# Self-attention stage: weight loads moved into the cross-attention stage, loops written out, input copies left out, quantisation jobs respaced

## The diff under test

Tiles for the four attention weights are allocated ahead of the cross-attention stage, and their loads are issued on that stage's SyncE queue after the keys and values of its step n = 8. In the self-attention stage the projections read the input `xnT` in place of the copy `xu`, the loops of all engines are written out, and VectorE does one quantisation job at the end of each of the tiles 4 to 11, where it did up to two a tile in the tiles 12 to 15.

```diff
 def stage_cross_attention(...)
@@ sync
                 if n < NP:
                     keys(n)
                 vals(n - 2)
+                if n == 8:
+                    attention_weights(sp, a, ahead, sa_in)
+            sp.wait_ge(sa_in, 64)
...
+def attention_weights(sp, a, ahead, sem):
+
+    for name, src in (("wq", "sa_QT"), ("wk", "sa_KT"), ("wv", "sa_VT"), ("wo", "sa_OT")):
+        sp.dma_start(ahead[name][:], a[src].rearrange("(c p) f -> p c f", p=P)).then_inc(sem, 16)
...
 def stage_self_attention(...)
@@ sync
-            for dst, src in ((wq, "sa_QT"), (wk, "sa_KT"), (wv, "sa_VT")):
-                sp.dma_start(dst[:], a[src].rearrange("(c p) f -> p c f", p=P)).then_inc(m["w_in"], 16)
-            sp.dma_start(wo[:], a["sa_OT"].rearrange("(c p) d -> p c d", p=P)).then_inc(m["w_in"], 16)
...
-            with sp.Fori(0, NU // 2) as g:
-                for p in range(2):
-                    swap(g * 2 + p, p)
+            for u in range(NU):
+                swap(u, u % 2)
@@ tensor
-            pe.wait_ge(m["w_in"], 64)
...
-                    if n == 0:
-                        pe.wait_ge(m["xu_ready"], u + 1)
...
-                            mm = nc.tensor.matmul(bank[:, 0:UT], w[:, c, f * P:(f + 1) * P], xu[:, p, c, :], start=(c == 0), stop=(c == DC - 1))
+                            mm = nc.tensor.matmul(bank[:, 0:UT], w[:, c, f * P:(f + 1) * P], xnT[:, c, u * UT:(u + 1) * UT], start=(c == 0), stop=(c == DC - 1))
...
-            with pe.Fori(0, NU // 2 - 1) as g:
-                attend(g * 2, 0, True)
-                attend(g * 2 + 1, 1, True)
-            attend(NU - 2, 0, True)
-            attend(NU - 1, 1, False)
+            for u in range(NU):
+                attend(u, u % 2, u + 1 < NU)
...
@@ vector
-            def stage_x(u, p):
-                nc.vector.tensor_scalar(xu[:, p], xnT[:, :, bass.ds(u * UT, UT)], 1.0, None, ALU.mult).then_inc(m["xu_ready"], 1)
...
-            def next_job(unrolled):
-                if unrolled and jobs:
+            def next_job(i):
+                if i >= 4 and jobs:
+                    if i == 4:
+                        dve.wait_ge(w_ffn_in, 48)
                     jobs.pop(0)()
...
-                    if more and t == 0:
-                        stage_x(u + 1, 1 - p)
                     fill(0)
-                    next_job(unrolled)
                     fill(1)
...
                     nc.vector.tensor_tensor(X[:, i, :], ps[:, 4, 0:D], X[:, i, :], ALU.add).then_inc(m["o_used"], 1)
-                    next_job(unrolled)
-
-            stage_x(0, 0)
+                    next_job(i)
```

More of the change, by code:

```diff
@@ L1568, in _, with stage_cross_attention @@
                     nc.scalar.copy(xnT[:, :, bass.ds(i * P, P)], ps[:, p, 0:DC * P].rearrange("p (c t) -> p c t", c=DC)).then_inc(used, 1)
-def stage_cross_attention(nc, X, xnT, consts, a, kT_scr, v_scr):
+def stage_cross_attention(nc, X, xnT, consts, a, kT_scr, v_scr, ahead):
     with ExitStack() as ctx:
@@ L1611, in stage_cross_attention @@
         kT_in, v_in, pm_in = ([s.sem(f"{n}{p}") for p in range(2)] for n in ("kT_in", "v_in", "pm_in"))
+        sa_in = s.sem("sa_in")
         block = ctx.enter_context(nc.Block())
@@ L1939, in _, with stage_self_attention @@
             update(NT - 1)
-def stage_self_attention(nc, X, xnT, consts, a, w_ffn):
+def attention_weights(sp, a, ahead, sem):
+    for name, src in (("wq", "sa_QT"), ("wk", "sa_KT"), ("wv", "sa_VT"), ("wo", "sa_OT")):
+        sp.dma_start(ahead[name][:], a[src].rearrange("(c p) f -> p c f", p=P)).then_inc(sem, 16)
+def stage_self_attention(nc, X, xnT, consts, a, w_ffn, ahead):
     with ExitStack() as ctx:
@@ L1953, in stage_self_attention @@
         ident = consts[:, C_IDENT]
[L1954 to L1958, removed]
+        wq, wk, wv, wo = (ahead[n] for n in ("wq", "wk", "wv", "wo"))
         q = s.sb("q", [P, 2, HC, UT])
@@ L1968, in stage_self_attention @@
         ps = s.ps("ps", [P, 8, 512])
-        names = ("w_in dve_step spacer xu_ready projA_made projA_used projD_made projD_used s_made s_used max_sub exp_ready prob_ready "
+        names = ("dve_step spacer projA_made projA_used projD_made projD_used s_made s_used max_sub exp_ready prob_ready "
                  "pT_made pT_ready z_made zA_ready zD_ready o_made o_used v_ready").split()
@@ L2015, in project @@
                             w, f = (wq, n) if n < 8 else (wk, n - 8)
-                            mm = nc.tensor.matmul(bank[:, 0:UT], w[:, c, f * P:(f + 1) * P], xu[:, p, c, :], start=(c == 0), stop=(c == DC - 1))
+                            mm = nc.tensor.matmul(bank[:, 0:UT], w[:, c, f * P:(f + 1) * P], xnT[:, c, u * UT:(u + 1) * UT], start=(c == 0), stop=(c == DC - 1))
                         else:
                             t, half = (n - 16) // 2, (n - 16) % 2
-                            mm = nc.tensor.matmul(bank, xu[:, p, c, t * P:(t + 1) * P], wv[:, c, half * 512:(half + 1) * 512],
+                            mm = nc.tensor.matmul(bank, xnT[:, c, u * UT + t * P:u * UT + (t + 1) * P], wv[:, c, half * 512:(half + 1) * 512],
                                                   start=(c == 0), stop=(c == DC - 1))
@@ L2171, in normalise, with attend @@
                 nc.vector.tensor_tensor(prob[:], prob[:], mx[:].unsqueeze(2).to_broadcast([P, H, S]), ALU.mult).then_inc(m["prob_ready"], 1)
-            def attend(u, p, more, unrolled=False):
+            def attend(u, p, more):
                 for t in range(2):
@@ L2524, in build_program @@
         stage_feature_major(nc, X, mean_rstd, consts, xnT, "fm3")
-        stage_cross_attention(nc, X, xnT, consts, a, kT_scr, v_scr)
-        stage_ln(nc, X, mean_rstd, "ln4")
-        stage_feature_major(nc, X, mean_rstd, consts, xnT, "fm4")
         w_ffn = s.sb("w_ffn", [P, FFN_COLS])
-        stage_self_attention(nc, X, xnT, consts, a, w_ffn)
+        with ExitStack() as inner:
+            t = Scope(nc, inner, "ahead")
+            ahead = {n: t.sb(n, shape) for n, shape in (("wq", [P, DC, 1024]), ("wk", [P, DC, 1024]), ("wv", [P, DC, 1024]), ("wo", [P, 8, D]))}
+            stage_cross_attention(nc, X, xnT, consts, a, kT_scr, v_scr, ahead)
+            stage_ln(nc, X, mean_rstd, "ln4")
+            stage_feature_major(nc, X, mean_rstd, consts, xnT, "fm4")
+            stage_self_attention(nc, X, xnT, consts, a, w_ffn, ahead)
         wT = s.sb("ffn_wT", [P, DC, 12 * P])
```

## The program it belongs to

```python
def _L1_attn_ref(x, Q, K, V, O):        # one of the stages; x is (32, 64, 256) here
    q = jnp.einsum('nhm,btm->bnth', Q, x)     # 16 heads of 64
    k = jnp.einsum('nhm,btm->bnth', K, x)
    v = jnp.einsum('nhm,btm->bnth', V, x)
    scores = jnp.einsum('bnqh,bnkh->bnqk', q, k)
    ...
    masked = jnp.where(causal, scores, jnp.float32(-10000000000.0))
    attn = jax.nn.softmax(masked, axis=-1)
    z = jnp.einsum('bnqk,bnkh->bnqh', attn, v)
    z = jnp.transpose(z, (0, 2, 1, 3)).reshape(x.shape[0], s, -1)
    return jnp.einsum('ma,bqa->bqm', O, z)

def reference(...):
    ...
    x = x + _L1_attn_ref(_layernorm(x, axis=-1), L1_attn_Q, L1_attn_K, L1_attn_V, L1_attn_O)
    x = x + _L1_ffn_ref(_layernorm(x, axis=-1), L1_ffn_w_gate, L1_ffn_w_up, L1_ffn_w_down)
    return x
```

## Where the time went without the edit

| | |
|---|---|
| median of 3 runs | 1978.06 us (1973.38 to 1980.46) |
| profiled execution, own time | 1974.85 us |
| profiled execution, span | 1973.0 us |
| mean granted TensorE clock | 0.826 of full speed |
| TensorE matmuls busy | 1468.8 us (74%) |
| VectorE busy | 1059.1 us (54%) |
| ScalarE busy | 640.0 us (32%) |
| self-attention stage, first input copy to last quantisation job | 1308.26 to 1667.8 us of the span |

### Its profile

One profiled execution on the slowest core, in us unless ns is written; L12 is line 12 of the kernel. 1 busy time (PEld: TensorE's weight loads), 2 busy tenths in 40 slices (PEclk: granted clock), 3 DMA queues, 4 the chain that ended last, 5 costly groups with the idle time before them and its releaser, 6 DMA issues. The chain is left out here.

```text
span 1973.0 us, 33765 instructions
## 1 busy us (share of the span) xinstructions
PE 1468.8 (74%) x12983; PEld 1016.4 (52%) x12983; DVE 1059.1 (54%) x2288; ACT 640.0 (32%) x1316; POOL 397.4 (20%) x522
## 2 busy tenths in 40 slices
PE   5668988988649443899994999947899986594027
PEld 2345856757427333566662777626667765241003
DVE  4458569296570447111113888734554565545971
ACT  2252443434302110112112888712222222235340
POOL 0025217053040002233422455400000000002400
PEclk9879688697667555899995999958999999697559
DMA  8404222123202040134413233230111000000001
GB/s 307 159 0 107 67 44 97 34 54 119 44 15 94 31 149 11 49 98 131 132 18 100 85 90 92 69 133 22 23 40 24 21 22 22 1 0 0 0 0 43
DMA packets 126885, 125.60 MB, mean 64 GB/s; under 512 B 46225, under 2 KB 108065, under 8 KB 125730
## 3 DMA queue, kind: packets, MB, share of 16 engines
q1 hardware_dynamic: 100194, 91.28, 15.7%
q10 hardware_dynamic: 20416, 24.12, 3.6%
q0 software_dynamic: 6144, 8.39, 2.3%
HBM read 83.92 MB, written 31.46 MB: 58 GB/s over the span
## 5 line engine op out<-in xcount | busy, mean ns | idle before, releaser
L2412 POOL TENSOR_SCALAR ff_u<-ff_u 128x2048 f32<-128x2048 f32 x6 | 34.5, 5749 | 553.9 <-ACT ff_u L2385 553.9
L1761 ACT ACTIVATE ca_prob<-ca_lg,ca_mn 128x256 f32<-128x256 f32 x256 | 127.4, 500 | 27.6 <-DVE ca_mn L1873 26.8
L1448 PE MATMUL ex_ps_h<-ex_xiT,moe_w 128*128 128x512 f32 x256 | 113.7, 603 | 1.3 <-DVE ex_xiT L1492 1.3
L1459 PE MATMUL ex_ps_y<-moe_w,ex_hT 128*128 128x256 f32 x512 | 112.4, 380 | 0.9 <-ACT ex_hT L1480 0.9
L1459 PEld LDWEIGHTS ex_ps_y<-moe_w,ex_hT 128*128 128x128 f32 x512 | 96.6, 190 | 15.9 <-issue 2.9
L1480 ACT ACTIVATE ex_hT<-ex_ps_h,moe_b 128x512 f32<-128x512 f32 x64 | 44.0, 687 | 175.7 <-PE ex_ps_h L1448 175.7
L1873 DVE CUSTOM_DVE_ANT_0 ca_lg<-ca_ps,ca_amb 128x256 f32<-128x256 f32 x256 | 93.0, 415 | 8.8 <-PE ca_ps L1665 8.0
L2349 PE MATMUL ff_ps<-main_xnT,main_ffn_wT 128*128 x192 | 84.3, 602 | 6.1 <-DVE main_xnT L2449 6.1
L2339 PE MATMUL ff_ps<-main_consts,ff_col 128*1 128x128 f32 x5 | 1.8, 352 | 115.1 <-DVE ff_col L2425 115.1
L2016 PE MATMUL sa_ps<-sa_xu,sa_wq 128*128 128x256 f32 x256 | 63.9, 406 | 29.8 <-DVE sa_xu L2147 14.8
L1422 POOL DMA_INDIRECT moe_out_scr<-ex_yg,moe_idx_tab x32 | 50.4, 1575 | 162.3 <-DVE ex_yg L1510 157.4
(11 more groups left out here) (355 smaller groups left out, 3394.3 us busy)
## 6 DMA issues: line engine op xcount, KB each, us to landing
moe_w<-in_L_ffn_W_dram SPq DMA_DIRECT2D x16, 1024.0 KB, 8.1
xa_ctxT<-in_ctxT_dram SPq DMA_DIRECT2D x32, 256.0 KB, 4.8
xa_ctxN<-in_ctx_dram SPq DMA_DIRECT2D x16, 512.0 KB, 6.5
kT_scr<-dn_kT ACTq DMA_DIRECT2D x16, 512.0 KB, 4.2
v_scr<-dn_v ACTq DMA_DIRECT2D x16, 512.0 KB, 4.9
ca_kT<-kT_scr SPq DMA_DIRECT2D x32, 256.0 KB, 2.7
ca_v<-v_scr SPq DMA_DIRECT2D x32, 256.0 KB, 2.7
sa_vs<-sa_v SPq DMA_DIRECT2D x16, 512.0 KB, 5.3
```

The lines of the kernel that those rows point to most:

```text
L1448: mm = nc.tensor.matmul(ps_h[:, k % 4, :], w1[:, p, f, k * P:(k + 1) * P], xiT[:, p, f, :], start=(f == 0), stop=(f == DC - 1))
L1459: mm = nc.tensor.matmul(ps_y[:, c // 2, (c % 2) * D:(c % 2 + 1) * D], hT[:, k, c * P:(c + 1) * P], w2[:, p, k, :], start=(k == 0), stop=(k ...
L1761: nc.scalar.activation(prob[:, n % 2, j], lg[:, n % 2, j], ACT.Exp, bias=mn[:, n % 2, j:j + 1], scale=-1.0, accum_out=sums[:, n // 2 % 2, ...
```

## Measured

Faster: a run takes 1.0% less time than it did.

The changed kernel took 1956.96 us (median of 4 runs, 1955.86 to 1960.16), the kernel before 1979.26 us (median of 4, 1973.38 to 1981.89). The ratio is 0.9895, with a 95% interval of 0.9882 to 0.9907: 22 us less, where 30.5 were predicted. The profiled execution of the changed kernel has a span of 1954.0 us, 19.0 less than before, at a mean granted clock of 0.825 (0.826 before).

The account below looks back on a forecast made before the run. TensorE was taken to set the stage's pace, at about 39.5 us a unit. 12 + 7.6 + 6 + 1.5 + 8 - 3 - 1.5 = about 30.5 us off 1978.06 gave 1947.5 us, between 1938 and 1960.

Parts of the forecast that it names:

- the weights' wait: Start of self-attention: TensorE no longer waits for the last weight load and begins at about 1308.5, not 1320.8; 12 us off.
- keys delayed in cross attention: Cross attention: with the 4 MB of weights among its loads, a late key tile costs 1 to 2 us, once; 1.5 charged.
- the second unit's chunks: Self-attention, second unit: without the input copy its first chunks run under the first softmax, transposes start 7.6 us sooner.
- the six later copies: Self-attention, later units: six waits of TensorE for an input copy, 6.6 us together, go away; 6 us counted.
- the loop's turns: Self-attention loop: three turns at 0.3 to 0.6 us each go away once written out; 1.5 us off.
- the jobs at the end: Last two units of self-attention: quantisation jobs no longer delay chunks, logits and the stage's end; 8 us off.
- 3 us charged where they went: Tiles 4 to 11: jobs, one at a time, mostly fit under VectorE's waits; 3 us charged for delayed chunk evictions.
- The way to the other side: Self-attention: 64x64 matmul bursts, about 11 us a unit, 70% slower written out; 46 us over six units, 1993 us; slower 0.03.

## Looking back

### Why the prediction was right in its direction and its cause, and wrong in three sizes

The main cause of the 22 us is the wait for the weights. TensorE stood 14.1 us at the start of self-attention until 4 MB had landed; with the loads put back there alone, the kernel took 1967.6 us, 9.5 us of the gain lost by its ratio, and the stretch from the last inputs of self-attention being normalised to its first eviction went from 6.7 back to 19.2 us. The jobs at the end of the stage were as large a cost by the trace, 12.0 us, but most of it came back where the jobs went.

- **12 us for the weights' wait.** Right: 12.8 us between the two traces, 12.5 by undoing it.
- **1 to 2 us, in the sum 1.5, for keys delayed in cross attention.** Right in the traced execution: 1.5 us. The 4 MB went into the same queue ahead of a mask and keys that TensorE needed soon after; the keys went out 4 us late, landed 8.7 us after their issue in place of 2.5, and TensorE stood 1.2 us. In three variants with the same loads the wait was 2.1 to 3.0 us, the granted clock fell to half for 3.4 us behind it, and the cost was 3.8 to 4.7 us, so the size is partly luck. With the loads issued behind the last values that wait was gone, and the kernel took 1950.4 us. Cross attention as a whole was 4.6 us longer than before; the other 3.1 us lie ahead of the loads and in its last two tiles, where the granted clock was at half for longer, and no run puts them down to the change. The Trainium skill, "DMA: Bandwidth & Descriptors", section "Queues, rings and completion order", says that a DMA engine takes the descriptors of a ring in order; the trace agrees, as the keys landed 1.5 us behind the last weights.
- **7.6 us for the second unit's chunks, once their input copy is gone.** This size failed: 4.1 us between the traces, 3.9 when the copies alone were put back (2.6 in the trace that had TensorE's loop back as well, at a granted clock of 0.83 and not 0.77). The copy was the last wait before those chunks, but two more stood right behind it. TensorE writes chunks to two banks in turn, and the evictions of the first two stood in the order of ScalarE and VectorE behind the same softmax: TensorE waited 3.3 us for the one and 0.8 us for the other. With three evictions moved ahead of it, the stretch fell from 17.9 to 14.9 us and the transposes began as the softmax ended, which is what the prediction had assumed.
- **6 us for the six later copies, 1.5 us for the loop's turns.** Right in sum, taken before the jobs move: with the jobs at the end in both, the six unit boundaries were 8.0 us shorter without copies and loops. Put back into the changed kernel, the copies cost only 3.7 us there, 1.2 us at each of the two boundaries without a job and 0.33 at each of the four with one, since a job now holds VectorE at the place that the copy left. Of the turns little is seen: the two boundaries at which the loop turned were 0.26 us longer than the others, 0.5 us in all. With TensorE's loop put back (and the copies in both kernels) the stage differed by 0.4 us; written-out code has stops of its own, 0.98 to 1.34 us in each of the first four units, inside bursts of 64x64 matmuls. What the other engines' loops cost was not tried.
- **8 us for the jobs at the end, 3 us charged where they went.** Both sizes failed. With the jobs alone put back at the end, the end was 12.0 us longer and tiles 4 to 11 were 9.0 us shorter, of which 1.7 are stops of TensorE that fell differently in the two executions: 7.3 us where 3 were charged. The prediction let the jobs fit under VectorE's waits, but its waits of 2.2 us for a chunk lie later in the unit; at the place of the job VectorE had 1.2 us to spare, so each job of 2.55 us delayed an eviction, and with it TensorE, by 1.2 us, and each scale search cost 1.9 us. At the end, 2.5 us had been counted behind the last x update, and it was 4.9: TensorE waited 2.7 us longer for the last job, and then ran the next stage's first 36 transposes in 6.6 us at a granted clock of 0.61, where the changed kernel took 4.1 us at 1.00. The net is 3 us, or 4.7 without the stops, against the 5 predicted; that the net came close is luck, as the two errors cancel.
- **The way to the other side, bursts 70% slower from written-out code.** It did not come: 64 matmuls of the scores took 1.16 us in both kernels, and those of the product with v 2.10 us in both where no stop fell into them; a stop made that 3.4 to 3.6 us, in four bursts. No run shows the 70%, and its price was too high as well: the bursts are 6.5 us of a unit (two of 1.16 and two of 2.10 us), not 11.

From trace to trace the terms are 12.8 (weights) + 10.0 (copies and loops, with the stops of the written-out code) + 3.0 (jobs, net) - 1.5 (late keys) - 3.1 (the rest of cross attention) + 0.7 - 0.3 (an earlier start of cross attention, a longer first unit) = 21.6 us, which is the 21.5 us of the traces but for rounding, and near the 22 us of the runs. The 10.0 us are the difference between the kernel before and the one with the jobs alone put back, from the first logits to the next layer norm (332.2 and 322.2 us). They stand where 15.1 were predicted, and 3.5 of the missing 5.1 are the second unit's. The time came out inside the range that was given; the sum was 8.5 us too large, and by the traced execution about 3 us of that are the part of cross attention that no step of the prediction covers and no run puts down to the change.

### What to carry to other kernels

When a wait is removed, look at what the freed work needs next in the same order: an eviction standing behind the same long operation hid almost half of the gain here (4.1 us of 7.6 came), and moving it is part of the change. Undo values don't add up where two changes use the same gap: the later copies, with the loops, were worth 8.0 us with the jobs elsewhere, and 3.7 us with the jobs in it. A filler job is free only if it fits the idle time at its own place, before the next eviction that the pacing engine waits for; the sum of idle time over the unit doesn't tell. Filler behind a stage's last result costs more than its length where the next stage starts with matmuls, if the granted clock falls while TensorE waits (4.9 us for a job of 2.55). A bulk load moved out of a wait should go behind the small loads of its queue that are needed soon, not ahead of them.

### What the runs showed of the hardware

TensorE's instructions come in over a DMA queue of their own: 13 packets and 0.21 MB, so 16 KB each, from 1430 to 1600 us in the written-out kernel, and none in the two later turns of a loop of two units, when TensorE's loop alone was put back. In bursts of small matmuls (64 in 2.10 us) TensorE stopped for 0.98 to 1.81 us with no other wait in the profile; in the changed kernel each of the four stops inside a burst began 1.0 to 1.4 us behind the start of such a packet.

The Trainium skill, "Runtime: NRT & Kernel Launch", section "Instruction fetch mechanics", says that instructions stream in blocks of 16 KiB, mostly hidden. The traces agree with the size of the block, and with "mostly": of 13 blocks in that stretch two went with a stop of 1.3 us. That these stops are the arrival of a block was not tried by itself; and the same code had four of them in the changed kernel's units one to four, and two in the kernel whose weight loads come last.

A load can take far longer to issue and to land behind large ones on the same queue: behind four of 1 MB, a mask of 32 KB took 3.98 us to issue and the keys (256 KB) landed 8.7 us after their issue, in place of 0.43 to 1.45 and 2.5 us.

TensorE's granted clock was at one of two levels, full (2.4 GHz) or half (1.2 GHz). It was at half for 3.4 us behind waits of 2.1, 2.7 and 3.0 us for the keys, and stayed full behind the waits of 1.2 us; each such dip cost 1.6 us.
